# Block sums of a graph kernel: each span's rows loaded once into a ring of four, with plain transfers, in place of an indexed load for every block

## The chip, the cores and the metric

The kernel runs on one core of a Trainium2 chip. The metric is the device time of one execution in microseconds (us); lower is better.

## The reference

12,500 nodes with 16 features, 400,000 edges (sender `src`, receiver `dst`, sorted by `dst`). Four graph convolution layers, then a layer norm, then a relational layer and a second layer norm. What matters here are the four convolutions:

```python
def _gcn_layer(nodes, senders, receivers, update_fn):
    n = update_fn(nodes)
    ...
    n = n * jax.lax.rsqrt(jnp.maximum(sender_deg, 1.0))[:, None]
    n = jax.ops.segment_sum(n[senders], receivers, num_segments=num_nodes)
    n = n * jax.lax.rsqrt(jnp.maximum(receiver_deg, 1.0))[:, None]
    return n
act = jax.nn.relu
n = _gcn_layer(nodes, senders, receivers, lambda x: act(x @ W_in + b_in))
n = _gcn_layer(n, senders, receivers, lambda x: act(x @ W_h0 + b_h0))
n = _gcn_layer(n, senders, receivers, lambda x: act(x @ W_h1 + b_h1))
n = _gcn_layer(n, senders, receivers, lambda x: x @ W_out + b_out)
```

The receivers are drawn as 12500 times the square of a uniform number, so low numbered nodes have many edges.

## The kernel before, in words

The nodes lie in 98 windows of 128. The edges lie in receiver order in 125 spans of 3200 (the program's NSUP). A setup sorts the edges of each span by the window of their sender, in groups of eight, and gives every edge a slot: a span has 32 slots on each of the 128 partitions. Then come four layers, each with two stages.

In the scatter stage of a layer TensorE picks the features of the senders with one-hot matrices (`pick_sets`, line 1495), ScalarE copies them out of PSUM (line 1314), and GpSimd stores them row by row at their places in `edge_rows` in DRAM with an indirect DMA (`scatter`, line 727). SP loads rows of sender numbers for the one-hots (line 596).

In the block stage the features of a span are summed into the windows of the receivers. A block is a pair of a span and a window that has edges in it; the blocks stand in order of the span and number 222 in a layer (125 spans and 97 further windows), so a span has one block at the start of the order and more later on. For a block

- GpSimd loads the whole span, 32 slots of 98 bf16 on each partition, into one of two buffers, with an indirect DMA whose row numbers stand in `staged_from` (`load_span`, line 739); it waits for the sum of the block before last and for the row numbers;
- ScalarE writes the receivers of the span relative to the window to `block_dst` (`stage_span`, line 1322) and copies the row numbers for GpSimd (line 1328), once the load that last read them has landed;
- VectorE compares `block_dst` with a row of numbers and writes 32 one-hot matrices to one of two buffers `oh_dst` (`mark_block`, line 1139, called the marks below);
- TensorE multiplies: 32 matmuls, one for a slot, into one of two PSUM banks (`sum_block`, line 1509);
- VectorE adds the bank to the window's sums (`add_block`, line 1153), after the marks of the next block.

The order on each engine is the program's; each block step is written by `rounds`, which puts the first block outside a loop and two blocks into each turn of a loop (line 497). The numbers that change from block to block are register values: VectorE loads the window (line 1151), ScalarE the first slot (line 1321). TensorE's addresses are the same for every second block, and its two waits use register values that are computed from the loop's counter (lines 1505 to 1507).

At the end of the kernel, in the relational layer, TensorE runs sums of another kind (line 1564): it loads up to four registers (line 1556), and each register sets the place in PSUM for two groups of three matmuls.

## Time and profile before

| | us |
|---|---|
| median of two runs | 17198.36 (17188.56 to 17208.15) |
| profiled execution, its own time | 17179.35 |
| span of the profiled execution | 17177.5 |
| the four scatter stages | about 1040 to 1090 each |
| the four block stages | about 1000 each |

The profile is one execution; its time and its span differ by what lies before the first and behind the last instruction. Busy times of an engine and idle times with what ended them are summed over all instructions of a line.
### The profile page before, as it was taken

The page shows a single profiled execution, that of the slowest core. Times are in us where ns is not written, and L with a number is a line of the kernel's source. Part 1 is how long each engine was busy: PE and PEld are TensorE (multiplying, and loading weights), DVE is VectorE, ACT ScalarE, POOL GpSimd, SP SyncE. Part 2 cuts the span into 40 slices and gives each one's busy share as a digit, 9 for nine tenths or more (in the row PEclk, how much of TensorE's full clock was granted, in tenths as well). Part 3 has the DMA queues.
Part 4 walks back from the last instruction along what each step waited for, and adds up shares of the span by engine and source line. Part 5 has one row for each costly group of instructions (what it writes and reads, how often), then busy time and mean ns, then how long its engine had stood idle before and what let it go on. Part 6 is the DMA issues. An engine that isn't in the chain of part 4 may idle for free.

```text
span 17177.5 us, 238645 instructions
## 1 busy us (share of the span) xinstructions
PE 6954.2 (40%) x74518; PEld 5502.2 (32%) x74519; DVE 7444.2 (43%) x10061; ACT 2624.6 (15%) x7093; POOL 7382.1 (43%) x7011
## 2 busy tenths in 40 slices
PE   0445555400444554445544455445566222222222
PEld 0333333300333553335533454334542222222221
DVE  1888888840212552135511355113553333333333
ACT  0000000000443114431144311442111000000000
POOL 4000000047555225542255422653213777777776
PEclk9655555555555775556655576556665555555555
DMA  9000000000676556765577655776543111101111
GB/s 308 18 2 2 2 2 2 1 13 14 224 240 219 183 182 224 243 218 186 170 246 241 210 182 179 246 242 203 184 172 132 7 7 7 7 7 7 7 7 8
DMA packets 624428, 2041.09 MB, mean 119 GB/s; under 512 B 189895, under 2 KB 308001, under 8 KB 550913
## 3 DMA queue, kind: packets, MB, share of 16 engines
q0 software_dynamic: 394336, 1209.63, 21.8%
q1 hardware_dynamic: 216240, 830.05, 15.4%
q10 hardware_dynamic: 13810, 0.91, 0.1%
q8 instruction: 20, 0.33, 0.0%
q14 instruction: 22, 0.18, 0.0%
HBM read 1389.60 MB, written 650.21 MB: 119 GB/s over the span
## 4 chain that ended last, share of the span: by engine, by line
DMA 31%; PE 18%; DVE 17%; POOL 16%; issue 11%; ACT 4%; DVEq 1%; ACTq 0%; POOLq 0%; SPq 0%
DMA edge_feature_rows<-arena,staged_to 18%; POOL arena L753 13%; DMA arena<-edge_feature_rows,staged_from 9%; PE ps L1509 9%; ACT arena L1314 4%; DVE arena L959 3%; POOL group_records L702 3%; PE ps L1413 3%; DMA arena<-node_relation_table,arena 2%; DVE arena L958 2%; PE ps L1422 2%; DVE arena L1139 2%; PE ps L1405 1%; PE ps L1408 1%; DMA edge_records<-arena 1%
## 5 line engine op out<-in xcount | busy, mean ns | idle before, releaser
L753 POOL DMA_INDIRECT arena<-node_relation_table,arena x3180 | 3024.1, 951 | 1372.2 <-issue 1372.2
L727 POOL DMA_INDIRECT edge_feature_rows<-arena,staged_to x2288 | 2603.6, 1138 | 1835.8 <-ACT arena L1314 1450.4
L1509 PE MATMUL ps<-arena 128*128 128x98 bf16 x28416 | 2158.9, 262 | 1772.8 <-DMA arena<-edge_feature_rows,staged_from 1101.3
L1495 PE MATMUL ps<-arena 128*128 x18304 | 1855.2, 280 | 2493.4 <-ACT arena L1314 2429.0
L1509 PEld LDWEIGHTS ps<-arena 128*128 128x128 bf16 x28416 | 2025.0, 131 | 1906.8 <-issue 1785.0
L1495 PEld LDWEIGHTS ps<-arena 128*128 128x128 bf16 x18304 | 1420.7, 136 | 2928.2 <-issue 2925.3
L1129 DVE TENSOR_SCALAR arena<-arena,pcol 128x4096 bf16<-128x4096 bf16 x572 | 738.0, 1291 | 3543.7 <-PE ps L1495 3514.4
L739 POOL DMA_INDIRECT arena<-edge_feature_rows,staged_from x888 | 976.1, 1099 | 2898.2 <-PE ps L1509 1892.0
L1564 PE MATMUL ps<-arena 128*128 128x32 bf16 x19080 | 925.8, 194 | 3082.6 <-issue 2493.9
L1139 DVE TENSOR_TENSOR arena<-iota_h,block_dst 128x4096 bf16<-128x4096 bf16 x888 | 2030.8, 2287 | 142.9 <-issue 84.4
L1564 PEld LDWEIGHTS ps<-arena 128*128 128x128 bf16 x19080 | 838.4, 108 | 3170.9 <-issue 3169.8
L1314 ACT CAST arena<-ps 128x784 bf16<-128x784 f32 x2288 | 1842.9, 812 | 0.0
L694 POOL MEMSET arena<- 128x5760 f32 x1 | 4.9, 4898 | 2971.6 <-PE ps L1422 2971.6
L1233 DVE COPY arena<-arena 128x15 int32 x212 | 40.5, 191 | 2693.1 <-DMA arena<-node_relation_table,arena 2693.1
L1422 PE MATMUL ps<-arena 128*128 128x96 bf16 x3125 | 543.5, 351 | 1343.5 <-DVE arena L974 1343.5
L1153 DVE TENSOR_TENSOR arena<-ps,arena 128x98 f32 x888 | 228.3, 257 | 1635.3 <-PE ps L1509 1619.0
L1422 PEld LDWEIGHTS ps<-arena 128*128 128x128 bf16 x3125 | 451.9, 146 | 1435.3 <-DVE arena L974 1352.8
L1313 ACT COPY staged_to<-dest_i 128x1 int32 (+1 forms) x2288 | 444.6, 194 | 2436.2 <-DMA edge_feature_rows<-arena,staged_to 2339.1
L1229 DVE TENSOR_SCALAR arena<-iota_u,arena 128x256 bf16<-128x256 bf16 x3180 | 649.7, 301 | 0.0
L1322 ACT ACTIVATE block_dst<-arena,block_shift 128x64 bf16 x888 | 308.9, 348 | 2182.0 <-DVE arena L1139 2044.9
L702 POOL DMA_INDIRECT group_records<-arena x500 | 484.6, 969 | 335.0 <-DVEq L1022 172.4
L1290 ACT ACTIVATE root<-stat 128x98 f32<-128x98 f32 x4 | 1.1, 286 | 4075.5 <-DVE stat L1179 4063.5
(270 smaller groups left out, 6996.3 us busy)
## 6 DMA issues: line engine op xcount, KB each, us to landing
arena<-group_source_rows SPq DMA_DIRECT2D x572, 1024.0 KB, 6.1
edge_feature_rows<-zero_row SPq DMA_DIRECT2D x25, 3920.0 KB, 18.4
node_relation_table<-arena SPq DMA_DIRECT2D x98, 765.0 KB, 3.4
arena<-node_relation_table,arena POOLq DMA_INDIRECT x3180, 2.4
edge_feature_rows<-arena,staged_to POOLq DMA_INDIRECT x2288
arena<-in_edge_attr SPq DMA_DIRECT2D x25, 1000.0 KB, 7.5
arena<-edge_feature_rows,staged_from POOLq DMA_INDIRECT x888, 5.0
group_records<-arena POOLq DMA_INDIRECT x500, 2.1
```

The costliest lines, as they stand in the source:

```text
L702: pool.indirect_dma_start(group_raw, bass.IndirectOffsetOnAxis(ap=place_i[:, s * SETS + a:s * SETS + a + 1], axis=0), raw[:, s, a, :], Non ...
L727: pool.indirect_dma_start(edge_rows, bass.IndirectOffsetOnAxis(ap=staged_to[:, j:j + 1], axis=0), got[:, j, :], None).then_inc(s_gst[j], 16)
L739: pool.indirect_dma_start(span_rows[:, par, :, :].rearrange("p v f -> p (v f)"), None, span_view, bass.IndirectOffsetOnAxis(ap=staged_from ...
L753: pool.indirect_dma_start(rows2[:, h, u, :], None, tab2, bass.IndirectOffsetOnAxis(ap=staged[:, h, u:u + 1], axis=0)).then_inc(s_rows[h], 16)
L1129: v.tensor_scalar(oh_src[:, par, :], row_buf[:, par, :], pcol1[:, 0:1], None, ALU.is_equal).then_inc(s_ohs, 1)
L1139: v.tensor_tensor(oh_dst[:, par, :, :].rearrange("p v (n t) -> p v n t", t=2), iota_h[:, :].rearrange("p (n t) -> p n t", t=2)[:, None, :, ...
L1229: last = v.tensor_scalar(onehot[:, h, u, :], iota_u[:, :], dst_rel[:, bass.ds((i * 2 + h) * U + u, 1)], None, ALU.is_equal)
L1314: act.copy(got[:, j, :].rearrange("p (b n) -> p b n", b=2), ps[:, 2 * j:2 * j + 2, 0:4 * FW]).then_inc(s_ev, 1)
L1422: last = pe.matmul(ps[:, 4 + m % 2, 0:3 * SLOTS], oh_p[:, m % 2, :, k], oh_v[:, m % 2, :, :, k].rearrange("p v n -> p (v n)"), start=k == ...
L1495: last = pe.matmul(ps[:, 2 * j + e // 4, e % 4 * FW:(e % 4 + 1) * FW], oh_src[:, par, (j * GE + e) * P:(j * GE + e + 1) * P], xb[:, bass.d ...
L1509: last = pe.matmul(ps[:, par, 0:FW], oh_dst[:, par, sk, :], span_rows[:, par, sk, :], start=sk == 0, stop=sk == SLOTS - 1)
L1564: last = pe.matmul(ps_flat[:, bass.ds(spans[k] * (S * H) + w * H, H)], hot, parts[:, h, part, u + k, :], start=False, stop=False, skip_gro ...
```

## The change

SP loads every span once, in order, with a plain DMA into a ring of four buffers (`ring`); the ring takes the place of the two span buffers, and `oh_dst` moves to the place of `xb`, which nobody reads in the block stage (so the column of ones in `xb` is written again in each layer). Two tables are made in the setup: `blk_ring_i`, the ring slot of each block (the number of its span modulo four), and `ring_free_i`, the number of blocks up to and with each span. SP loads a span into a slot when the last block of the span four earlier has been summed. GpSimd only waits for the loads in order and counts them up in `s_loaded`. ScalarE waits on that count before it writes `block_dst`, and no longer copies row numbers. TensorE loads the ring slot of the block into a register and addresses the moving operand by it.

```diff
         area(AT_C, AT_C + C_W)
-        span_rows = carve(2 * SETS * ROWG, BF16).rearrange("p (a v f) -> p a v f", a=2, f=FW)
+        ring = carve(RING * SETS * ROWG, BF16).rearrange("p (a v f) -> p a v f", a=RING, f=FW)
+        area(AT_XB, AT_DST)
         oh_dst = carve(2 * SLOTS * P, BF16).rearrange("p (a v n) -> p a v n", a=2, v=SLOTS)
...
+            span_grid = edge_rows[0:NREAL, :].rearrange("(s p v) f -> p s (v f)", p=P, v=SETS)
             for l in range(4):
...
                 rounds(sp, TSETS, load_rows)
+                for j in range(4):
+                    sp.wait_ge(s_gst[j], 16 * TSETS * (l + 1))
+                sp.wait_ge(s_g1, T1 * (l + 1) + 8)
+
+                def load_span(s, m):
+                    sp.dma_start(ring[:, m, :, :].rearrange("p v f -> p (v f)")[:, None, :],
+                                 span_grid[:, bass.ds(s, 1), :]).then_inc(s_ld[m], 16)
+
+                def load_span_behind(s, m):
+                    blocks = sp.value_load(ring_free_i[0:1, bass.ds(s - RING, 1)], min_val=1, max_val=NB)
+                    sp.wait_ge(s_mm2, blocks + (l * NB + 2))
+                    sp.sem_inc(s_store, 1)
+                    load_span(s, m)
+
+                for s in range(RING):
+                    load_span(s, s)
+                with sp.Fori(1, NSUP // RING) as i:
+                    for m in range(RING):
+                        load_span_behind(i * RING + m, m)
+                for m in range(NSUP % RING):
+                    load_span_behind(NSUP // RING * RING + m, m)
...
                 rounds(pool, TSETS, scatter)
-                for j in range(4):
-                    pool.wait_ge(s_gst[j], 16 * TSETS * (l + 1))
-                pool.sem_inc(s_begun, 1)
-
-                def load_span(b, par, k):
-                    pool.wait_ge(s_mm2, b + (l * NB + 1))
-                    pool.wait_ge(s_from, b + (l * NB + 1))
-                    pool.sem_inc(s_begun, 1)
-                    pool.indirect_dma_start(span_rows[:, par, :, :].rearrange("p v f -> p (v f)"), None, span_view,
-                                            bass.IndirectOffsetOnAxis(ap=staged_from[:, par:par + 1], axis=0)
-                                            ).then_inc(s_gb[par], 16)
-
-                rounds(pool, NB, load_span)
+                with pool.Fori(0, NSUP // RING) as i:
+                    for m in range(RING):
+                        pool.wait_ge(s_ld[m], i * 16 + (l * ceil_div(NSUP - m, RING) * 16 + 16))
+                        pool.sem_inc(s_loaded, SLOTS)
+                for m in range(NSUP % RING):
+                    pool.wait_ge(s_ld[m], (l + 1) * ceil_div(NSUP - m, RING) * 16)
+                    pool.sem_inc(s_loaded, SLOTS)
...
             v.wait_ge(s_row9, 1)
-            v.tensor_scalar(blk_idx[:, :], ps[:, 3, 0:2 * P], float(P), pcol[:, 0:1], ALU.mult, ALU.add)
+            v.tensor_copy(blk_ring_i[:, :], ps[:, 3, 0:2 * P])
+            link(v.tensor_scalar(junk2[:, 0:NB], ps[:, 3, 0:NB], pcol[:, 0:1], None, ALU.is_le, ALU.add,
+                                 accum_out=starts2[:, 0:1]))
+            v.tensor_scalar(start_diag2, ident[:, :], starts2[:, 0:1], None, ALU.mult).then_inc(s_free_dg, 1)
+            v.tensor_scalar(blk_ring_i[:, :], blk_ring_i[:, :], RING - 1, None, ALU.bitwise_and)
...
+            v.wait_ge(s_free_ps, 1)
+            link(v.tensor_copy(ring_free_i[:, :], ps[:, 2, 0:P]))
...
-            v.memset(xb[:, :, 3 * H:FW], 1.0)
             for l in range(4):
 
+                v.memset(xb[:, :, 3 * H:FW], 1.0)
...
                 def stage_span(b, par, k):
                     act.wait_ge(s_ohd, b + (l * NB + 1))
                     slot = act.value_load(blk_slot_i[0:1, bass.ds(b, 1)], min_val=0, max_val=(NSUP - 1) * SLOTS)
+                    act.wait_ge(s_loaded, slot + (l * NSUP + 1) * SLOTS)
                     act.activation(block_dst[:, par, :, :],
                                    dst_f.rearrange("p s v -> p (s v)")[:, bass.ds(slot, SLOTS)][:, :, None].to_broadcast(
                                        (P, SLOTS, 2)), ACT.Identity, bias=block_shift[:, bass.ds(b, 1)]
                                    ).then_inc(s_bdst, 1)
-                    if l or not (isinstance(k, int) and k == 0):
-                        act.wait_ge(s_gb[par], k * 16 + l * (B0, B1H)[par] * 16)
-                    act.copy(staged_from[:, par:par + 1], blk_idx[:, bass.ds(b, 1)]).then_inc(s_from, 1)
...
+            pe.wait_ge(s_free_dg, 1)
+            pe.matmul(ps[:, 2, 0:P], ones[:, :], start_diag2, start=True, stop=True).then_inc(s_free_ps, 1)
...
                 def sum_block(b, par, k):
-                    pe.wait_ge(s_gb[par], k * 16 + (l * (B0, B1H)[par] * 16 + 16))
+                    _, turn = nc.values_load_multi_w_load_instructions(
+                        blk_ring_i[0:1, bass.ds(b, 1)], engines=[PE_ENGINE], min_val=0, max_val=RING - 1,
+                        skip_runtime_bounds_check_because="they are taken modulo the ring")
                     pe.wait_ge(s_ohd, b + (l * NB + 3))
                     pe.wait_ge(s_acc2, b + (l * NB + 1))
                     for sk in range(SLOTS):
-                        last = pe.matmul(ps[:, par, 0:FW], oh_dst[:, par, sk, :], span_rows[:, par, sk, :],
+                        last = pe.matmul(ps[:, par, 0:FW], oh_dst[:, par, sk, :],
+                                         ring[:, bass.ds(turn[0], 1), sk, :].rearrange("p a f -> p (a f)"),
                                          start=sk == 0, stop=sk == SLOTS - 1)
                     last.then_inc(s_mm2, 1)
```

On TensorE, the loop of the block stage (`sum_block`) before: the loop's begin, and the two blocks of one turn. ISA and REGISTER_ALU are register operations (the profile calls the first FUSED_REGOPS and the second ALU_OP), MATMUL x32 are 32 matmuls with their weight loads.

```order
L497 UNCONDITIONAL_BRANCH
L497 ISA
L1506 ISA
L1507 REGISTER_ALU
L1509 MATMUL ps<-arena 128x98 x32
L1505 ISA
L1506 REGISTER_ALU
L1507 REGISTER_ALU
L1509 MATMUL ps<-arena 128x98 x32
L497 REGISTER_ALU
L497 COMPARE_AND_BRANCH
```

The same place now, where lines are 26 further down and the loop's own 4: the loop's begin, the first two of the 32 slots of its first block, and the end of that block with the begin of the second.

```order
L501 UNCONDITIONAL_BRANCH
L501 ISA
L1529 TENSOR_LOAD blk_ring_i
L1532 REGISTER_ALU
L1533 REGISTER_ALU
L1535 ISA
L1535 MATMUL ps<-arena 128x98
L1535 ISA
L1535 MATMUL ps<-arena 128x98
L1529 ISA
L1529 TENSOR_LOAD blk_ring_i
L1532 REGISTER_ALU
```

The 32 matmuls of a block stood alone; now each has a register operation ahead of it, and ahead of each block stands a load of one register from SBUF.

On GpSimd, from the last scatter of a layer to the first of the next, before:

```order
L727 DMA edge_feature_rows<-arena,staged_to 137216x784
L497 REGISTER_ALU
L497 COMPARE_AND_BRANCH
L739 DMA arena<-edge_feature_rows,staged_from 128x3136
L497 UNCONDITIONAL_BRANCH
L497 ISA
L739 DMA arena<-edge_feature_rows,staged_from 128x3136
L736 REGISTER_ALU
L739 DMA arena<-edge_feature_rows,staged_from 128x3136
```

On SP, behind the last load of sender rows of a layer, now:

```order
L501 COMPARE_AND_BRANCH
L611 DMA arena<-edge_feature_rows 128x3136 x4
L622 UNCONDITIONAL_BRANCH
L622 ISA
L615 TENSOR_LOAD ring_free_i
L615 ISA x2
L616 REGISTER_ALU
L611 ISA
L611 DMA arena<-edge_feature_rows 128x3136
```

The span loads left GpSimd for SP: four in a row at the begin of the stage, then one for each span with a register load and a wait ahead of it.

## Rows read from the trace of the kernel before

**Rows 1.** The page: span, and lines 1509 and 739 of its costliest groups.
```profile
span 17177.5 us, 238645 instructions
...
L1509 PE MATMUL ps<-arena 128*128 128x98 bf16 x28416 | 2158.9, 262 | 1772.8 <-DMA arena<-edge_feature_rows,staged_from 1101.3
...
L739 POOL DMA_INDIRECT arena<-edge_feature_rows,staged_from x888 | 976.1, 1099 | 2898.2 <-PE ps L1509 1892.0
```

**Rows 2.** First block stage: us, busy PE, PEld, DVE, ACT, POOL; clock, DMA share, GB/s.
```profile
5457.00:6452.00 995.00, 542.28 (x7104) 510.66 (x7104) 555.55 (x452) 119.45 (x445) 256.43 (x224) 0.70 0.54 180
```

**Rows 3.** Timeline, first block stage: start us, us, engine, line, operation [idle before].
```profile
5901.46 2.28 DVE L1139 TENSOR_TENSOR arena<-iota_h,block_dst 128x4096 bf16<-128x4096 bf16 x1
...
5903.85 4.60 PE L1509 MATMUL ps<-arena 128*128 128x98 bf16 x64 [3.48 <-DVE arena L1139]
...
5904.53 0.35 ACT L1322 ACTIVATE block_dst<-arena,block_shift 128x64 bf16 x1 [0.61 <-issue]
...
5907.42 0.94 POOL L739 DMA_INDIRECT arena<-edge_feature_rows,staged_from  x1 [5.22 <-PE ps L1509]
5907.45 0.26 DVE L1153 TENSOR_TENSOR arena<-ps,arena 128x98 f32 x1 [3.71 <-PE ps L1509]
5907.91 2.29 DVE L1139 TENSOR_TENSOR arena<-iota_h,block_dst 128x4096 bf16<-128x4096 bf16 x1 [0.20 <-issue]
...
5912.55 1.73 PE L1509 MATMUL ps<-arena 128*128 128x98 bf16 x19 [4.10 <-DMA arena<-edge_feature_rows,staged_from]
```

**Rows 4.** DMA issues: count, KB each, median us from issue to landing.
```profile
arena<-group_source_rows SPq DMA_DIRECT2D x572, 1024.0 KB, 6.1
...
arena<-edge_feature_rows,staged_from POOLq DMA_INDIRECT x888, 5.0
```

**Rows 5.** Timeline, the first block stage's begin and end.
```profile
5457.22 4.50 DVE L1139 TENSOR_TENSOR arena<-iota_h,block_dst 128x4096 bf16<-128x4096 bf16 x2 [14.77 <-ACT block_dst L1322]
...
5463.05 0.97 POOL L739 DMA_INDIRECT arena<-edge_feature_rows,staged_from  x1 [2.70 <-issue]
...
5468.33 2.77 PE L1509 MATMUL ps<-arena 128*128 128x98 bf16 x32 [16.32 <-DMA arena<-edge_feature_rows,staged_from]
...
6443.20 0.26 DVE L1153 TENSOR_TENSOR arena<-ps,arena 128x98 f32 x1 [4.42 <-PE ps L1509]
```

**Rows 6.** Busy time by stretch (columns as in rows 2), within one pair of sums.
```profile
5904.50:5905.00 0.50, 0.50 (x10) 0.50 (x8) 0.00 (x0) 0.35 (x1) 0.00 (x0) 0.50 0.99 414
...
5907.50:5908.00 0.50, 0.50 (x16) 0.50 (x13) 0.30 (x2) 0.00 (x0) 0.50 (x1) 1.00 0.00 0
```

**Rows 7.** Line 1564, 14010.4 to 14011.45: ns min/median/max, first and last start us.
```profile
L1564 PE MATMUL ps<-arena x21: 187/188/207, 14010.6 to 14011.4; 128*128 128x32 bf16 x21
L1564 PEldq FUSED_REGOPS  x8: 46/46/46, 14010.5 to 14011.4; - x8
```

**Rows 8.** Timeline of the same place, TensorE.
```profile
14010.56 1.16 PE L1564 MATMUL ps<-arena 128*128 128x32 bf16 x24 [13.70 <-issue]
```

**Rows 9.** Lines 1495 and 1493, 5140.6 to 5140.9, register operations of TensorE.
```profile
L1495 PEldq FUSED_REGOPS  x1: 55/55/55, 5140.7 to 5140.7; - x1
...
L1493 PEldq ALU_OP  x2: 32/34/36, 5140.6 to 5140.8; - x2
```

**Rows 10.** Line 497, 5907 to 5908.5, TensorE's operations of the loop.
```profile
L497 PEldq ALU_OP  x1: 32/32/32, 5907.5 to 5907.5; - x1
...
L497 PEldq COMPARE_BRANCH  x1: 207/207/207, 5907.6 to 5907.6; - x1
...
L497 PEldq FUSED_REGOPS  x1: 50/50/50, 5907.9 to 5907.9; - x1
```

**Rows 11.** Register loads at lines 1489, 1556 (TensorE) and 1151 (VectorE).
```profile
L1489 PEldq TENSOR_LOAD <-set_win_i x572: 327/380/1049, 4364.3 to 11755.2; - x191
...
L1556 PEldq TENSOR_LOAD <-arena x848: 328/999/1019, 13161.7 to 17143.3; - x170
...
L1151 DVEq TENSOR_LOAD <-blk_win_i x888: 299/304/339, 5471.2 to 12741.8; - x178
```

More of the change, by code:

```diff
@@ L28 @@
 SLOTS = SETS * GE
+RING = 4
 BIG = 8388608.0
@@ L142, in build @@
         DST_W = NSUP * SLOTS
-        C_W = 9792
+        C_W = 9760
         AT_ACC = PD_W
@@ L299, in build @@
         blk_slot_i = sb("blk_slot_i", [P, 2 * P], I32)
-        staged_from = sb("staged_from", [P, 2], I32)
+        ring_free_i = sb("ring_free_i", [P, P], I32)
         edge_pair = sb("edge_pair", [P, 2], I32)
@@ L327, in build @@
         blk_win_i = sb("blk_win_i", [P, 2 * P], I32)
-        blk_idx = sb("blk_idx", [P, 2 * P], I32)
+        blk_ring_i = sb("blk_ring_i", [P, 2 * P], I32)
         dest_i = sb("dest_i", [P, TT * P], I32)
@@ L444, in build @@
         s_blk = sem("block_tables_ready")
-        s_from = sem("block_rows_staged")
         s_bdst = sem("block_dst_made")
@@ L453, in build @@
         s_gst = [sem(f"edge_features_stored_{j}") for j in range(4)]
-        s_gb = [sem(f"span_features_loaded_{h}") for h in range(2)]
+        s_ld = [sem(f"span_features_loaded_{m}") for m in range(RING)]
+        s_loaded = sem("slots_of_spans_loaded")
+        s_free_dg = sem("ring_ends_on_diagonal")
+        s_free_ps = sem("ring_ends_spread")
         s_ohd = sem("block_onehots_made")
@@ L503, in build @@
         T0, T1H = ceil_div(TSETS, 2), TSETS // 2
-        B0, B1H = ceil_div(NB, 2), NB // 2
         block = ctx.enter_context(nc.Block())
@@ L717, in _ @@
             pool.wait_ge(s_lo_st, 16)
-            span_view = edge_rows[0:NREAL, :].rearrange("(r v) f -> r (v f)", v=SETS)
             for l in range(4):
```

## The prediction

> **What bounds the kernel now.** I read the page first for its two costliest matmul lines and for the load that the change replaces [rows 1]. Line 1509, the sums of the blocks, is the costliest on TensorE (28,416 matmuls, 32 for each of 888 blocks), and the largest part of its idle time (1101.3 us) is put down to the indirect load of line 739. Then I asked for the busy time by stage: four of the stretches are block stages of about 1000 us each, one a layer, and in them no engine is full: TensorE 542 of 995 us, VectorE 556, GpSimd 256 [rows 2]. A stage in which nobody is full is held by a loop of waits, so next comes the timeline of two blocks [rows 3]. TensorE sums two blocks from 5903.85, and the next two from 5912.55: 8.70 us for two. In between, the end of the first sum lets VectorE add it at 5907.45 and GpSimd issue the next load at 5907.42; GpSimd takes 0.94 us over it, the rows land 5.0 us after the issue [rows 4], and only then can TensorE go on. Two buffers, each refilled only after its own sum: that is the loop. Over the first layer the 222 blocks take from 5468.33 (first sum) to 6443.20 (last addition), 974.9 us, 4.39 us each [rows 5].
>
> **What the change removes.** The loads leave this loop: 125 for a layer in place of 222, on SP's queue, four buffers ahead. A plain load of 1024 KB lands in 6.1 us [rows 4] while stores run beside it, and a span has 784 KB; even 5.0 us each, one after another, would be 625 us a layer. They stay hidden if the blocks take longer than that, and below they do. GpSimd's 0.94 us and ScalarE's index copies go too; neither is then waited for. On SP a load needs a register load, some register operations and the issue, some 1 us by estimate (0.33 and a few times 0.1, below), every 8.7 us; behind it stand only the row loads of the next layer, which wait for that layer's features anyway. If loads were all that held the stage, the next limits would be these. VectorE: 2.29 us for the marks, then the addition; the marks of the block after next wait for a sum and its addition, so 3.60 us (sum begun to addition begun) + 0.46 (to the marks) + 2.29 + 0.1 = 6.45 us for two blocks, 3.2 each [rows 3]. TensorE's array: the single sum at 5468.33 took 2.77 us for 32 matmuls, about 0.08 us apart [rows 5]; the granted clock in the first sum of a pair is 0.50, that is 1.2 GHz; late in the pair it is 1.00, 2.4 GHz, and more matmuls fall into the same half microsecond [rows 6].
>
> **What it adds, and why I think that decides.** The moving operand of a sum now lies in the ring slot that a register names, and the order of TensorE shows what that makes of 32 matmuls: a register operation ahead of every one (the rows ISA; the trace calls them FUSED_REGOPS), one load of a register from SBUF, and two more register operations for the waits. Before, the 32 matmuls stood alone. The trace of before has such a mixture at line 1564: one register operation for three matmuls. Eight of these operations lie between 14010.5 and 14011.4, so 0.9 us over seven steps, 0.13 us a step, although each is busy for only 46 ns; more finely, the 24 matmuls take 1.16 us, less 0.19 for the last one 0.97 over 23 matmuls, 0.127 us for three [rows 7, 8]. What in this is the operation, and what the matmuls? At line 1495 eight matmuls follow one such operation (5140.7), and the sequencer is at its next register operation by 5140.8 [rows 9]: to pass eight matmuls on takes it next to nothing. So the step is nearly all register operation, and with one matmul in place of three it stays about as long. I take 0.125 us. From the tenths of its row [rows 7] it lies between 0.114 (0.8/7) and 0.143 (1.0/7); if the step were only what such an operation costs next to another one, its 0.046 and the 0.06 us or so that lie between the end of one of the loop's own operations and the start of the next (32 ns busy, 0.1 us from start to start [rows 10]), it is 0.105; and if the queue behind the sequencer hid it, the array's 0.08 would stand.
>
> The sum for one block on TensorE: 32 steps of 0.125 = 4.00 us. One register load: 0.33 us where it is quick, as at line 1489's shortest and VectorE's single word (0.30), and 1.00 at line 1556, which loads up to four words [rows 11]; this one loads one, so I take 0.33, plus 0.06 to the next operation. Two operations for waits, 0.1 each, by the start to start distance of the loop's own [rows 10]. Once in two blocks the loop's own end (5907.5 to 5907.9) and 0.1 for an operation that computes an address: 0.5, so 0.25, with 0.05 as an allowance for the first step, which computes one thing more. Together 4.00 + 0.39 + 0.20 + 0.30 = 4.89 us. All of this is in order on one sequencer, so it adds up; before, the same loop end and waits were hidden, because the sequencer was ahead of the array: it was at the loop's end at 5907.5 [rows 10], while the array worked to 5908.45 [rows 3]. VectorE's 3.2 us and the loads (125 in 1086 us, 8.7 us each) now lie beside it.
>
> The Trainium skill (DMA: Bandwidth & Descriptors, Latency and other measured facts) puts the floor of a register load at about 600 ns. The trace does not agree for TensorE: 327 ns is the shortest at line 1489 [rows 11]. By the page's figure the block would take 0.27 us longer and the kernel an estimated 240 us more.
>
> **Where a wait is added.** ScalarE now waits until the span has landed and only then prepares the block's destinations, and VectorE's marks and TensorE's sum are queued behind that. Inside a layer the ring is ahead, so it costs nothing; if that cover were gone, each span would cost up to its 5.0 us. At a layer's start the marks of the first block were made before the load (5457.22, load issued at 5463.05) [rows 5]; now they come after it: 0.35 us on ScalarE (line 1322) and 2.29 on VectorE [rows 3] with two handovers, less the 0.97 us of GpSimd's issue: +3 us a layer by estimate, between 0 and 8 (four loads share the first transfer). The setup gains some short operations on VectorE and one matmul, and xb's column of ones is rewritten in each layer: 2 us in all.
>
> **Sum.** 222 x 4.89 = 1085.6 us against 974.9, +110.7, and 3 more: +113.7 a layer, +455 in four, +2: +457. The profiled execution took 17179.35 us (span 17177.5 [rows 1]), so 17636, say 17640 us, 2.7% more. The runs of before have a median of 17198.36, 0.1% above the profiled one, which I leave aside. With steps of 0.118 to 0.132 us a block takes 4.67 to 5.11 and the kernel 17440 to 17840: this forecast's own range.
>
> **Rivals.**
> 1. *The queue hides the register operations.* Place: TensorE's sequencer in the block stage. If it runs ahead of the array as it did with plain matmuls, a block costs 32 x 0.08 + 0.89 = 3.45 us, above VectorE's 3.2. Then 888 x (4.39 - 3.45) = 835 us are saved, less 14: 16360 us. For it: the array is slow at 1.2 GHz, and TensorE's queue holds waiting matmuls. Against it: the stream of line 1564 [rows 7, 8], where the array has less to do (32 columns in place of 98) and still gets its matmuls in steps of 0.127. It decides for faster as soon as a step is below 0.109 us (4.39 = 0.89 + 32 x 0.109).
> The Trainium skill (TensorE: Matmul & The Clock Gate, Back-to-back issue gap) states that the spacing in a stream of weight loads and matmuls comes from these two, pipelined through a 64-deep queue, about 81 ns at 128 columns. By that rule this rival holds; the stream at line 1564 does not follow it.
> 2. *A step is just the register operation*, 0.105 us: a block 32 x 0.105 + 0.89 = 4.25, so -124 + 14: 17070 us. For it: the distance of plain register operations. Against: the measured step [rows 8] is longer.
> 3. *The register load is slow too*, 1.00 us as at line 1556: a block takes 5.56 us, 888 x 1.17 = 1039 + 14: 18230 us. For it: the median there, 999 ns; against: four words there, one here.
> That the loads starve the blocks is no rival by these rows: they would have to take 8.7 us each.
>
> **How the numbers follow.** Forecast 0.60, rival 1 0.13, rival 2 0.15, rival 3 0.12. About 2% is what a measurement of this kernel tells from no change (344 us, a block of 4.76 us); a sixth of the forecast's own range lies below that. Faster by over 2%: 0.13. Within 2%: 0.15 + 0.10 = 0.25. Slower: 0.50 + 0.12 = 0.62. The range goes from just below rival 2, 17040, to 18100, short of rival 3; it leaves out rival 1 and the most of rival 3, some 2 in 10.
>
> **What would show it.** Right: in the block stages TensorE's register operations of the new sum line are 0.12 to 0.13 us apart, the stages last about 1100 us, the waits of TensorE at that line are for "issue" and no longer for a DMA, VectorE waits for TensorE, and a span's load lands in about 5 us with its buffer long free. Wrong: matmuls 0.08 us apart or less in the block stages (rival 1), 0.105 (rival 2), register loads near 1 us (rival 3), or TensorE or ScalarE waiting for the new loads.

## The result, and the profile after

The changed kernel takes 17749.94 us (median of two runs, 17743.21 to 17756.68) against 17198.36: a ratio of 1.0321, 95% interval 1.0276 to 1.0365. It is slower, as forecast; the time lies in the range and 110 us above the 17640 that was predicted. The profiled execution of after took 17756.68 us, span 17754.0, 577 us more than that of before.

The page of after: the span, the first lines of its costliest groups, and the new load:

```profile
span 17754.0 us, 268232 instructions
...
L1535 PE MATMUL ps<-arena 128*128 x28416 | 3764.6, 260 | 712.8 <-issue 649.7
...
L1163 DVE TENSOR_TENSOR arena<-iota_h,block_dst 128x4096 bf16<-128x4096 bf16 x888 | 2030.4, 2287 | 206.6 <-issue 113.8
...
L1177 DVE TENSOR_TENSOR arena<-ps,arena 128x98 f32 x888 | 230.6, 260 | 2089.8 <-PE ps L1535 2089.8
...
arena<-edge_feature_rows SPq DMA_DIRECT2D x500, 784.0 KB, 4.3
```

Against [rows 1], the sums' idle time is no longer put down to a load: 649.7 us of it are "issue", time in which TensorE waited for nothing that the profile shows, and at this line it is now busy for 3764.6 of the some 4400 us of the four block stages. A span's plain load lands 4.3 us after its issue, where the indexed one took 5.0 [rows 4], and 500 loads stand in place of 888.

The stages, by the additions of the first layer (number of them, first and last start), in before and after:

```profile
L1153 DVE TENSOR_TENSOR arena<-ps,arena x222: 250/259/263, 5472.0 to 6443.2; 128x98 f32 x111
```
```profile
L1177 DVE TENSOR_TENSOR arena<-ps,arena x222: 258/260/261, 5470.5 to 6569.3; 128x98 f32 x111
```

971.2 us before and 1098.8 after, over 221 steps: 4.39 and 4.97 us a block. This measure is used for every run below. The four stages of after last 1098.8 to 1099.3 us; those of before 971.2, 957.6, 964.0 and 962.1. Together that is 541.7 of the 577 us.

The same stretch by engine (busy us and instructions of each, granted clock, DMA share, GB/s):

```profile
5470.00:6569.00 1099.00, 936.77 (x7072) 735.35 (x7072) 551.35 (x441) 75.75 (x218) 0.00 (x0) 0.50 0.26 88
```

The granted clock is 0.50, that is 1.2 GHz, for the whole stage; in before's pairs it changed between 0.50 and 1.00 [rows 6]. DMA moves 88 GB/s. Two blocks in the timeline, at the time of [rows 3]:

```profile
5898.24 4.23 PE L1535 MATMUL ps<-arena 128*128 x32 [0.96 <-issue]
...
5902.99 4.09 PEld L1535 LDWEIGHTS ps<-arena 128*128 128x128 bf16 x32 [0.68 <-issue]
5903.00 4.25 PE L1535 MATMUL ps<-arena 128*128 x32 [0.53 <-issue]
5903.35 0.26 DVE L1177 TENSOR_TENSOR arena<-ps,arena 128x98 f32 x1 [2.74 <-PE ps L1535]
5904.03 2.29 DVE L1163 TENSOR_TENSOR arena<-iota_h,block_dst 128x4096 bf16<-128x4096 bf16 x1 [0.42 <-issue]
...
5908.16 1.05 PE L1535 MATMUL ps<-arena 128*128 x7 [0.91 <-issue]
```

A sum now takes 4.25 us, less 0.26 for the last matmul 3.99 over 31 steps: 0.129 us a matmul. The next one begins 5.16 us after this one, the one before began 4.76 us earlier; half of the blocks pay for the loop's end. What lies between sums is "issue". VectorE waits for TensorE and marks in the shadow of the sums. The sequencer's operations in that sum, and all loads of the slot's number (duration min/median/max in ns, first and last start):

```profile
L1535 PEldq FUSED_REGOPS  x32: 46/46/60, 5902.9 to 5906.9; - x32
```
```profile
L1529 PEldq TENSOR_LOAD <-blk_ring_i x888: 297/302/321, 5453.7 to 13317.6; - x178
```

32 operations of 46 ns are spread over the whole sum, one ahead of each matmul. In the four stages together, 23,308 of the 27,528 steps from one operation to the next within a sum last 120 to 129 ns, and one in eight 150 to 189 ns; the mean is 129 ns. What makes some steps longer the trace doesn't show.

### The profile page after: what moved, and what is told of

It is laid out like the page before. It is cut to its first block, busy times and chain, and to the rows that moved or that the text cites. A ratio compares the mean times of both kernels' runs of the same rounds, so it can differ in the third digit from the quotient of the medians.

```text
span 17754.0 us, 268232 instructions
## 1 busy us (share of the span) xinstructions
PE 8563.1 (48%) x74520; PEld 6434.2 (36%) x74521; DVE 7472.0 (42%) x10069; ACT 2453.7 (14%) x6205; POOL 6394.2 (36%) x6123
## 4 chain that ended last, share of the span: by engine, by line
PE 30%; DMA 20%; POOL 18%; issue 13%; DVE 13%; ACT 4%; ACTq 0%; POOLq 0%; SPq 0%; DVEq 0%
PE ps L1535 21%; DMA edge_feature_rows<-arena,staged_to 17%; POOL arena L771 15%; ACT arena L1338 3%; DVE arena L977 3%; POOL group_records L727 3%; PE ps L1435 2%; DVE arena L976 2%; PE ps L1444 2%; PE ps L1427 1%; PE ps L1430 1%; DMA arena<-node_relation_table,arena 1%; DMA edge_records<-arena 1%; PE ps L1553 1%; PE ps L1554 1%
## 5 line engine op out<-in xcount | busy, mean ns | idle before, releaser
L1535 PE MATMUL ps<-arena 128*128 x28416 | 3764.6, 260 | 712.8 <-issue 649.7
L1535 PEld LDWEIGHTS ps<-arena 128*128 128x128 bf16 x28416 | 2954.7, 104 | 1523.0 <-issue 852.4
L1519 PE MATMUL ps<-arena 128*128 x18304 | 1857.4, 280 | 2525.7 <-ACT arena L1338 2477.7
L1519 PEld LDWEIGHTS ps<-arena 128*128 128x128 bf16 x18304 | 1422.3, 136 | 2961.1 <-issue 2958.7
L1591 PEld LDWEIGHTS ps<-arena 128*128 128x128 bf16 x19080 | 837.8, 108 | 3167.3 <-issue 3165.6
L1444 PEld LDWEIGHTS ps<-arena 128*128 128x128 bf16 x3125 | 451.9, 146 | 1435.4 <-DVE arena L992 1353.0
L1435 PE MATMUL ps<-arena 128*128 128x98 bf16 x3125 | 570.5, 354 | 0.0
```

The costliest lines, as they stand in the source:

```text
L1435: last = pe.matmul(tally, oh_lo[:, m % 2, :, k], oh_w[:, j, :, k], start=False, stop=False, skip_group_check=True)
L1444: last = pe.matmul(ps[:, 4 + m % 2, 0:3 * SLOTS], oh_p[:, m % 2, :, k], oh_v[:, m % 2, :, :, k].rearrange("p v n -> p (v n)"), start=k == ...
L1519: last = pe.matmul(ps[:, 2 * j + e // 4, e % 4 * FW:(e % 4 + 1) * FW], oh_src[:, par, (j * GE + e) * P:(j * GE + e + 1) * P], xb[:, bass.d ...
L1535: last = pe.matmul(ps[:, par, 0:FW], oh_dst[:, par, sk, :], ring[:, bass.ds(turn[0], 1), sk, :].rearrange("p a f -> p (a f)"), start=sk == ...
L1591: last = pe.matmul(ps_flat[:, bass.ds(spans[k] * (S * H) + w * H, H)], hot, parts[:, h, part, u + k, :], start=False, stop=False, skip_gro ...
```

## The experiments

My theory: the register operation ahead of every matmul sets TensorE's step. Rival A: the array, at its low granted clock, is what is slow. Rival B: the ring's loads and the waits on them hold the blocks. Single runs have one time; those with an interval were timed in three rounds. The kernel before ran beside each of them on the same chip, at 17172 to 17183 us in the median.

**One register operation for a block.**

```diff
-   ring[:, bass.ds(turn[0], 1), sk, :]
+   ring[:, bass.ds(turn[0], 1), 0, :]
```

> The changed kernel, with one edit: all 32 matmuls of a block read part 0 of the ring slot, in place of parts 0 to 31, so that one computed address serves all of them (the sums are then those of part 0 alone). Loads, ring, waits, matmuls and columns stay. Theory (a register operation ahead of every matmul paces TensorE's sequencer): 31 of the 32 operations of a block go, the array's own 0.08 us a matmul is left, a block takes 32 x 0.08 + 0.89 = 3.45 us, or VectorE's 3.2 if that is more, in place of 4.97; 17750 - 888 x 1.5 = about 16400 us. Rival A (the array at its low granted clock is what is slow): nothing changes on the array, so 4.97 us a block and 17750 us. Rival B (the waits on the ring's loads, which ScalarE passes on, hold the blocks): nothing changes there, so 4.97 us a block and 17750 us.

Measured: 15780.79 us. A layer's additions (the second, as the first is some 25 us longer) and its stage by engine:

```profile
L1177 DVE TENSOR_TENSOR arena<-ps,arena x222: 252/259/263, 7252.6 to 7853.0; 128x98 f32 x111
```
```profile
7253.00:7853.00 600.00, 343.95 (x7057) 312.08 (x7055) 541.21 (x441) 75.85 (x218) 0.00 (x0) 1.00 0.47 162
```

2.72 us a block, and VectorE is busy for 541 of 600 us. Loads, ring and waits were those of the changed kernel, so rival B falls. The theory's direction held and its size did not: 3.45 us was worked out with the array at 1.2 GHz and the sequencer's 0.89 us added on top. The granted clock is 1.00 here, so the sums are shorter, and VectorE's marks and addition are the limit.

**24 and 16 register operations.** Both edits are of the same line, here the one with 16:

```diff
-   ring[:, bass.ds(turn[0], 1), sk, :]
+   ring[:, bass.ds(turn[0], 1), sk // 2 * 2, :]
```

> The changed kernel, with one edit: of the 32 matmuls of a block the first 16 read the even parts of the ring slot in pairs (0, 0, 2, 2, ...), so that 24 addresses are computed for a block in place of 32 (the odd ones of the first 16 parts are left out of the sums, the even ones counted with the wrong selection). Theory (each register operation costs its step, 0.124 us as its rows stand apart in the changed kernel): 8 operations less, 0.99 us less, a block takes 3.98 us in place of 4.97; 17750 - 888 x 0.99 = about 16870 us. If an operation that is left out gives back only the 0.105 us at which plain register operations follow each other, 4.13 us a block and 17000 us. Rivals A and B (the array's clock; the waits on the ring's loads): 4.97 us a block, 17750 us.

> The changed kernel, with one edit: the 32 matmuls of a block read the even parts of the ring slot in pairs (0, 0, 2, 2, ... 30, 30), so that 16 addresses are computed for a block (the sums leave out the odd parts and take the even ones twice). Theory (each register operation costs its step): 32 operations gave 4.97 us a block, 24 gave 3.95, so 0.128 us each, and 16 give 2.93 us, just above VectorE's 2.72; 17750 - 888 x 2.04 = about 15940 us. If the array's own time for two matmuls sets a pair's step (0.16 us at the low granted clock), 3.45 us and 16400 us.

Measured: 16834.96 and 16129.61 us. First layer of the run with 24:

```profile
L1177 DVE TENSOR_TENSOR arena<-ps,arena x222: 259/260/263, 5472.1 to 6344.7; 128x98 f32 x111
```

872.6 us, 3.95 a block: eight operations fewer give back 1.02 us, 0.128 each, the step of the timeline. The 32 matmuls and their 32 weight loads are all still there. With 16, the first and the second layer:

```profile
5474.00:6214.00 740.00, 529.18 (x7061) 472.09 (x7059) 541.18 (x440) 75.81 (x218) 0.00 (x0) 0.79 0.39 131
7367.00:8037.00 670.00, 481.51 (x7062) 400.69 (x7059) 546.44 (x441) 75.82 (x218) 0.00 (x0) 1.00 0.43 145
```

Here the straight line ends: 3.03 us a block where the clock is 1.00, 3.35 where it is 0.79, between the 2.93 of the theory and the 3.45 of the array's time at low clock. The third layer lies between them (697 us at 0.90), the fourth is like the second (671 us at 1.00). In the second layer all but one of the sums take less than 2.5 us, in the first 90 of 222 take 2.5 us or more: with 16 operations the array's clock begins to count. The 2.93 of the theory, 15940 us, was not reached, as VectorE's 2.72 us is now so near that the two engines wait for each other: in 600 us of the second layer TensorE for VectorE for 169 us, VectorE for TensorE for 89.

**Half the columns.**

```diff
-   pe.matmul(ps[:, par, 0:FW], ..., ring[:, bass.ds(turn[0], 1), sk, :])
+   pe.matmul(ps[:, par, 0:FW // 2], ..., ring[:, bass.ds(turn[0], 1), sk, 0:FW // 2])
```

> The changed kernel, with one edit: each of the 32 matmuls of a block multiplies 49 of its 98 columns (the other half of the sums is left out). Register operations, loads, waits and the additions stay. Theory (the sequencer's register operations pace the block): the array has half the columns to stream and the time stays, 4.9 to 5.0 us a block, 17690 to 17760 us. Rival A (the array at its low granted clock): half the columns are worth up to 32 x 0.04 = 1.3 us a block, so 3.7 us a block and about 16600 us. Rival B (the waits on the ring's loads): 17750 us.

Measured: 17750.27 us, 4.97 us a block.

```profile
L1535 PE MATMUL ps<-arena x28416: 217/221/222, 5468.9 to 13320.4; 128*128 x199
```
```profile
L1177 DVE TENSOR_TENSOR arena<-ps,arena x222: 259/260/263, 5474.0 to 6572.9; 128x98 f32 x111
```

A matmul takes 221 ns in place of 260, and the stage 1098.9 us as before the edit. The array had time to spare, at a granted clock of 0.50. This edit halves the columns and leaves the weight loads; that these set the step is excluded by the run with 24 operations and by [rows 5], where 32 weight loads and matmuls took 2.77 us. So rival A falls.

**The kernel before, with its buffer named by a register.**

```diff
+   _, turn = ...values_load...(blk_half_i[0:1, par:par + 1], engines=[PE_ENGINE], ...)
-   pe.matmul(..., span_rows[:, par, sk, :])
+   pe.matmul(..., span_rows[:, bass.ds(turn[0], 1), sk, :])
```

> The kernel before, with one edit: the buffer that a block's 32 matmuls read (block number modulo two) is named by a register, loaded from a two-word table for each block, in place of being written into the instructions. Indexed loads, the two buffers and all waits of the kernel before stay. Theory (register operations pace TensorE): one block's sum now takes 32 x 0.124 = 4.0 us and the register load, the pair of buffers is refilled behind it as before, so a block takes 4.8 to 5.1 us in place of 4.35, and the time is 17200 + 888 x (0.45 to 0.75) = 17600 to 17870 us, as slow as the changed kernel though not one load was changed. Rival A (the array's clock): 4.35 us a block, 17200 us. Rival B (it is the new loads and the waits on them that cost): 4.35 us a block, 17200 us.

Measured: 17939.69 us beside 17173.97 of before on the same chip. A sum and the row of its register operations:

```profile
5913.79 4.25 PE L1514 MATMUL ps<-arena 128*128 x32 [0.57 <-DMA arena<-edge_feature_rows,staged_from]
```
```profile
L1514 PEldq FUSED_REGOPS  x28416: 46/46/65, 5457.7 to 13510.7; - x199
```

The sum is as long as in the changed kernel, 4.25 us, though not one load was changed. The addressing alone costs more than the whole change. A block takes 5.21 us, above the 5.1 I gave; what TensorE waited for in 1100 us of the first layer:

```profile
PE ps L1514 <- DMA arena<-edge_feature_rows,staged_from: 103.4, 128, 3.8
PE ps L1514 <- DVE arena L1155: 95.1, 74, 1.5
```

The two buffers' loads still come late at times. With TensorE paced by register operations in both kernels, the ring with its plain loads is worth 5.21 - 4.97 = 0.24 us a block.

**The ring filled by block, all of TensorE's addresses written in.** Slot by block number, so that the program knows it; the table on SP now holds the number of the block's span, without the modulo, and TensorE's loop has four blocks in a turn:

```diff
-   blocks = sp.value_load(ring_free_i[...])
-   sp.wait_ge(s_mm2, blocks + (l * NB + 2))
    ...
-   load_span(s, m)
+   sup = sp.value_load(blk_ring_i[0:1, bass.ds(b, 1)], ...)
+   sp.wait_ge(s_mm2, b + (l * NB - 1))
    ...
+   load_span(sup, m)
...
-   ring[:, bass.ds(turn[0], 1), sk, :]
+   ring[:, m, sk, :]
```

> The changed kernel with its ring of four kept, but filled by block in place of by span: block b's rows go by a plain load on SP's queue into buffer b modulo four (222 loads a layer, a span's rows loaded again for each of its blocks; only the row's address in memory comes from a register, on SP), so TensorE's matmuls have their addresses written in and no register operation. ScalarE's wait on the ring goes too. Nothing is left out of the computation. Theory (register operations pace TensorE; without them the next limits are VectorE, 2.72 us a block in the run with one register operation, and the loads: 784 KB at the 240 GB/s that the stage before them moves, 3.3 us): 2.75 to 3.4 us a block, 17174 - 888 x (4.36 - 2.75 to 3.4) = 15750 to 16320 us. Rival B (plain loads into a ring and their waits are what costs): no gain on the changed kernel, 17700 us or more, as there are now 222 loads a layer in place of 125.

Measured: 15727.52 us (15716.51 to 15737.95); ratio to before 0.9151, interval 0.9133 to 0.9168. The second layer:

```profile
7242.00:7831.00 589.00, 356.15 (x7068) 323.59 (x7066) 541.21 (x441) 75.89 (x218) 0.00 (x0) 1.00 0.86 298
```
```profile
7500.31 1.61 PE L1526 MATMUL ps<-arena 128*128 128x98 bf16 x32 [0.68 <-DVE arena L1156]
```

2.67 us a block, a little below the 2.75 that was expected, and VectorE is busy for 92%. A sum takes 1.61 us at clock 1.00, and TensorE waits for the marks. The loads move 298 GB/s: the 240 GB/s of the scatter stage, from which I took the upper end of 3.3 us, was no limit for them. This is the fastest version of the study.

**The changed kernel with four copies of the matmuls, and branches.** In a first version the two waits of the block stand ahead of the loop over the slots, in a second one inside each branch, where the diff has its line of dots:

```diff
+   for m in range(RING):
+       with pe.If(turn[0] == m):
+           ...
+           last = pe.matmul(ps[:, par, 0:FW], oh_dst[:, par, sk, :], ring[:, m, sk, :], ...)
```

> The changed kernel with its loads, ring and waits untouched: TensorE still loads the slot's number into a register, but then branches on it to one of four copies of the 32 matmuls, each with its slot written in. Nothing is left out of the computation. Theory: a block costs the sequencer a register load and its compare (0.4 us), two operations for the waits (0.2), four compares and branches (about 0.25 each) and the loop's part (0.25), some 1.9 us, and the 32 matmuls pass in next to nothing, so VectorE's 2.72 us sets the block; 15750 to 15900 us. If a taken branch costs the sequencer a microsecond or more, a block takes 3 to 4.5 us and the time is 16000 to 17300 us. Rival B (the ring and its waits): 4.97 us a block, 17750 us, as nothing is changed there.

> The kernel with four copies of the 32 matmuls and branches, with one edit: TensorE's two waits (for the selection and for the addition) stand inside each copy, behind the branches, in place of ahead of them, so that the sequencer can load the register and branch while the block before is still summed. Nothing is left out of the computation. Theory (the branches cost about 0.26 us each and are late only because they stood behind the waits): they are hidden now, VectorE's 2.72 us sets the block, 15720 to 15800 us. If it is something else of the branches that costs (the code that a branch fetches, for one), the block stays at 3.2 to 3.4 us and the time at 16230 us.

Measured: 16226.75 us (16208.66 to 16253.68; ratio 0.944, interval 0.942 to 0.946) and 15768.33 us (15759.46 to 15779.71; ratio 0.918, interval 0.9165 to 0.9195). The 15750 to 15900 us expected of the first version did not come. What VectorE waits for in some 700 us of the first and 500 us of the second version (us in all, times, longest):

```profile
DVE arena L1177 <- PE ps L1537: 132.3, 83, 2.4
```
```profile
DVE arena L1177 <- issue: 23.5, 93, 0.3
DVE arena L1163 <- issue: 19.2, 93, 0.2
```

Four compares and branches ahead of one sum, in the first version, and that layer by engine; then four in the second version:

```profile
L1535 PEldq COMPARE_BRANCH  x4: 68/200/207, 7503.3 to 7504.1; - x4
```
```profile
7385.00:8104.00 719.00, 443.60 (x7070) 410.60 (x7069) 542.19 (x441) 75.82 (x218) 0.00 (x0) 0.84 0.39 135
```
```profile
L1533 PEldq COMPARE_BRANCH  x4: 68/200/207, 7502.3 to 7503.1; - x4
```

In the first version they come after the wait for the marks, which VectorE ended at 7503.15, and the sum behind them starts at 7504.19; a block takes 3.2 to 3.4 us. With the waits inside the copies they run while VectorE is still at the block's marks, which end at 7503.37, the sum starts at 7503.50, and the block is at VectorE's 2.71. The clock changes with it: it is 0.84 in the first version and 0.99 in the second, and in the first a fifth of the sums take about 2.8 us in place of 1.61. How much of the 3.2 us this makes, no run separates. The other cause that was named, code that a branch fetches, has little room: 8 of the first version's 3552 compares and branches last over 1 us, 19 us in all.

The additions of a layer in the second version:

```profile
L1177 DVE TENSOR_TENSOR arena<-ps,arena x222: 250/258/261, 7244.8 to 7844.2; 128x98 f32 x111
```

So the ring is worth 8% when TensorE's matmuls have fixed addresses, and the register load, the compares and the branches then cost next to nothing. That each span is loaded only once adds nothing to it: filled by block, with 222 loads a layer in place of 125, it was as fast (15728 us). Whether it is the four buffers or the plain loads that count was not tried.

**A second address in each register operation.**

```diff
-   oh_dst[:, par, sk, :]
+   oh_dst[:, bass.ds(half[0], 1), sk, :]
```

> The changed kernel with one thing added: the selection's half (block number modulo two) that a block's matmuls take as stationary operand is named by a second register, loaded for each block from a two-word table; the program still has one register operation ahead of each matmul, which now computes two addresses. Nothing is left out of the computation. Theory (what counts is how many register operations there are, 0.124 us each, and how many register loads, 0.33 us each): one load more, so 5.3 to 5.4 us a block in place of 4.97, and 17750 + 888 x (0.33 to 0.4) = about 18050 to 18110 us. If an operation's length counts by the addresses that it computes, a step grows by up to its 46 ns: 32 x 0.046 = 1.5 us a block more, 6.8 us, about 19400 us. Rivals A and B: 17750 us, or the load's 0.33 us hidden too.

Measured: 18974.78 us, 6.34 us a block, between the two numbers.

```profile
L1540 PEldq FUSED_REGOPS  x520: 42/74/74, 5900.0 to 5998.7; - x174
```
```profile
L1534 PEldq TENSOR_LOAD <-half_i x888: 296/305/572, 5461.9 to 14541.6; - x178
```

The operation takes 74 ns in place of 46, so 32 x 0.028 = 0.90 us a block, and the second load with the gap behind it about 0.36: 1.26 of the 1.37 us that were added. Operations count, and so does what each computes.

**Before, once more**, for the part of the 577 us that doesn't lie in the block stages.

> The kernel before, once more, unchanged: its four scatter stages, from the first scatter's start to the last one's end, were 1077 to 1093 us, 1083 in the mean, where those of the changed kernel were 1084 to 1096, 1090 in the mean. If that is the spread of one kernel, some of the four come out at 1090 or more; if the changed kernel's are truly longer, the mean of these four is again near 1083. The time is 17140 to 17210 us in either case.

Measured: 17182.42 us. First and last start of the 572 scatters, by layer, in before, before again, and after:

```profile
L727 POOL DMA_INDIRECT edge_feature_rows<-arena,staged_to x572: 956/963/2228, 4367.5 to 5458.1; - x191
L727 POOL DMA_INDIRECT edge_feature_rows<-arena,staged_to x572: 955/963/2233, 6491.1 to 7568.1; - x191
L727 POOL DMA_INDIRECT edge_feature_rows<-arena,staged_to x572: 955/963/2251, 8585.0 to 9666.0; - x191
L727 POOL DMA_INDIRECT edge_feature_rows<-arena,staged_to x572: 957/963/2250, 10691.1 to 11766.3; - x191
```
```profile
L727 POOL DMA_INDIRECT edge_feature_rows<-arena,staged_to x572: 955/961/2345, 4365.8 to 5449.9; - x191
L727 POOL DMA_INDIRECT edge_feature_rows<-arena,staged_to x572: 954/961/2228, 6472.2 to 7563.5; - x191
L727 POOL DMA_INDIRECT edge_feature_rows<-arena,staged_to x572: 954/961/2256, 8584.6 to 9673.6; - x191
L727 POOL DMA_INDIRECT edge_feature_rows<-arena,staged_to x572: 954/961/2252, 10698.3 to 11784.7; - x191
```
```profile
L751 POOL DMA_INDIRECT edge_feature_rows<-arena,staged_to x572: 954/961/1999, 4367.9 to 5455.1; - x191
L751 POOL DMA_INDIRECT edge_feature_rows<-arena,staged_to x572: 954/961/1861, 6617.2 to 7710.1; - x191
L751 POOL DMA_INDIRECT edge_feature_rows<-arena,staged_to x572: 955/961/1888, 8870.3 to 9953.5; - x191
L751 POOL DMA_INDIRECT edge_feature_rows<-arena,staged_to x572: 954/961/1904, 11113.5 to 12208.3; - x191
```

The four together: 4323.8, 4350.8 and 4358.1 us. By these three alone the 34 us between the two profiles could be the spread of one kernel. The traces of the other runs, read in the same way, speak against it: the run of before with its buffer named by a register has 4339 us, and the eight other runs with the ring have 4353 to 4378. The three without the ring have 4338 us in the mean, the nine with it 4364, and no run of the one kind reaches into the other. So some 26 us go with the ring kernels; what in them makes the scatter stages longer, no run shows.

All in one table:

| kernel | register operations a block | us a block (layer) | time, us |
|---|---|---|---|
| before | 0 | 4.39 (first) | 17198 |
| after | 32 | 4.97 (first) | 17750 |
| half the columns | 32 | 4.97 (first) | 17750 |
| 24 addresses | 24 | 3.95 (first) | 16835 |
| 16 addresses | 16 | 3.03 (second) | 16130 |
| one address | 1 | 2.72 (second) | 15781 |
| four copies, wait then branch | 0 | 3.26 (second) | 16227 |
| four copies, branch then wait | 0 | 2.71 (second) | 15768 |
| ring by block, no register | 0 | 2.67 (second) | 15728 |
| before by register | 32 | 5.21 (first) | 17940 |
| second register | 32, two addresses each | 6.34 (first) | 18975 |

## Why the prediction was right, point by point

**What bounds before, and what the change takes out of it.** Right: with the loads out of the loop and fixed addresses, a block falls from 4.39 to 2.71 us.

**The step of a matmul behind a register operation.** Right in mechanism, a little short in size in the mean: 0.125 us was taken from the stream of line 1564 [rows 7, 8]; the timeline of after gives 0.129 and the run with 24 operations 0.128. That is 0.13 us more for a block. The usual step, 0.120 to 0.129, was as forecast; the one in eight that is longer makes the difference. The rest of a block, 0.89 in the prediction, measured 4.97 - 32 x 0.129 = 0.84. So a block took 0.082 us more than the 4.89 of the forecast, 888 x 0.082 = 73 us in all: the mis-sized term, in which the two errors partly cancel.

The Trainium skill (TensorE: Matmul & The Clock Gate, Back-to-back issue gap) lets the spacing of a stream of weight loads and matmuls come from these two, about 81 ns at 128 columns. Where no register operation stands between them, the trace goes below that, with 1.61 us for 32 at 98 columns and a granted clock of 1.00, some 45 ns each; with one ahead of each matmul it does not agree: 0.129 us, the same for 98 and for 49 columns.

**The register load.** 0.33 us was taken; its rows in after are 0.30. Rival 3 with its 1.00 us did not come. The Trainium skill (DMA: Bandwidth & Descriptors, Latency and other measured facts) gives such a load a floor of about 600 ns; 888 loads here took 297 to 321 ns.

**Before's block time.** 4.39 us of the first layer was used for all four. The other three stages were 7 to 14 us shorter, which makes about 30 us of the miss.

**The start of a layer.** +3 us each was estimated. In the first layer, from the last scatter's start to the first addition, it is 5472.0 - 5458.1 = 13.9 us before and 5470.5 - 5455.1 = 15.4 after: +1.5. The setup's 2 us measured 0.4 by the first scatter's start.

**The sum.** 457 forecast, 577 between the two profiles: 73 for the step, 30 for before's other layers, 34 for the scatter stages, less some 13 for the starts, the setup and what follows the layers, and less 5 for the 222nd step of each layer, which the forecast counts and the measure from addition to addition does not: 576. The scatter stages are a term that the prediction put at nothing; some 26 us of it go with the ring, the rest is within the spread of before.

**The rivals.** Rival 1 (the queue hides the register operations) and rival 2 (0.105 us a step) are excluded by the step. But the price of rival 1 was wrong. It took the array's 0.08 us at 1.2 GHz and added the sequencer's 0.89; with the operations truly out of the way the granted clock was 0.99, a sum took 1.61 us, the sequencer's part was hidden, and VectorE's 2.71 us was the bound: 15768 us, not 16360. The 3.2 us that the prediction gave VectorE went wrong in the same place, as it carried 3.60 us from the first sum's start to its addition.

**What would show it.** The signs that came: the steps 0.129, the stage 1099 us, "issue" in front of TensorE, VectorE waiting for TensorE, the load in 4.3 us. The steps lie inside the forecast's 0.12 to 0.13 in the mean, near the upper end. One sign of being wrong seems to be there, ScalarE waiting for the new loads, which GpSimd counts (first layer of after, 5500 to 6560: us in all, times, longest):

```profile
ACT block_dst L1347 <- POOLq L758: 293.6, 56, 5.5
```

It is not a wait that holds the block. ScalarE's operations from the end of the wait before to line 1347 take 0.79 us with such a count in them (to 5897.19) and 0.80 without one (to 5907.16), and the run with one register operation needs 2.72 us a block with the same loads and waits.

## What to carry to other kernels

Each different address that is worked out from a register was an operation of its own on TensorE's sequencer (one for a block where all 32 matmuls read the same part, 32 where each read another), and a row of 46 ns busy was a step of 0.129 us in this stream. Before a loop of many short matmuls is given such addresses, multiply that step by their number and compare with what the change saves. Choose the buffer by something that the program knows (the block number), or branch once to copies with fixed addresses, and put the waits behind the branch. When a wait is removed, work out the next bound from the engines' own rows with the clock that they will have then, not with the one of the stage as it was.

## What was not expected of the hardware

The granted clock of the block stage was 0.70 in before, 0.50 with a register operation ahead of every matmul, 0.56 with 24 for 32 matmuls, 0.79 to 1.00 with 16, and, with the ring, 0.99 to 1.00 with one or none, but 0.83 to 0.84 where the branches stood behind the waits. Of the kernels with the ring, the shorter stage was also the one with the faster array: 32 matmuls took 1.61 us in place of 4.25. What of the gain belongs to the clock alone was not tried; at 2.71 us a block VectorE is the bound, so it does not set the time there.

A register operation that computes two addresses took 74 ns in place of 46, and the block grew by about as much for each of its 32. Plain loads of whole spans moved 298 GB/s in the fastest version, above the 240 that the scatter stage moves.
